# Transposing expert outputs at the edge of a tile, one tile later

## The diff under test

`back` no longer stands in the middle of a tile for tile t-2; it stands at the start of the step, ahead of `turn`, for tile t-3. ScalarE's `e_copy` keeps its place in the step and GpSimd's `give_back` its loop, both for tile t-3. The last two steps keep the old order for tiles 14 and 15, after tile 13 at the start of step 16. The high halves of the first expert's weights (`in_high(0, 0)`, `out_high(0, 0)`) are made after the first gelu of the residual MLP instead of ahead of the two `res_keep` copies.

```diff
--- before.py
+++ after.py
@@ -1088,6 +1088,8 @@
                 pe.wait_ge(r_kept, KEPT)
 
                 def step(t, e, k):
+                    if t <= NT and real(t - 3):
+                        back(t - 3)
                     if real(t + 1):
                         turn(t + 1, (k + 1) % 4)
                     for c in range(IC):
@@ -1100,7 +1102,7 @@
                             down(t - 1, e if k % 2 else e - 1, (k - 1) % 4, c)
                         if isinstance(t, int) and t == NT:
                             res_down(pe, EARLY, EARLY % 2, EARLY % 4, c)
-                        if c == 1 and real(t - 2):
+                        if c == 1 and t >= NT and real(t - 2):
                             back(t - 2)
 
                 schedule(pe, step)
@@ -1143,11 +1145,11 @@
                     act.activation(rows[:, b, j, 0:D], rows[:, b, j, 0:D], ACT.Copy, scale=coef_all[:, b, j, 3:4])\
                         .then_inc(y0_ready, 1)
 
-                in_high(0, 0)
-                out_high(0, 0)
                 res_keep(act, 0)
                 res_keep(act, 1)
                 res_gelu(act, EARLY, EARLY % 2, 0)
+                in_high(0, 0)
+                out_high(0, 0)
                 res_gelu(act, EARLY, EARLY % 2, 1)
                 s_norm(0, 0)
                 res_gelu(act, EARLY, EARLY % 2, 2)
@@ -1167,9 +1169,12 @@
                             out_high(e + 1, 1 - k // 2)
                         gelu(t, e, k, 1)
                     if isinstance(t, int) and t == NT:
+                        e_copy(t - 3, 1 - k % 2)
                         for c in range(2):
                             res_gelu(act, EARLY + 1, (EARLY + 1) % 2, c)
-                    if real(t - 2):
+                    if t < NT and real(t - 3):
+                        e_copy(t - 3, 1 - k % 2)
+                    if t >= NT and real(t - 2):
                         e_copy(t - 2, k % 2)
                     if real(t):
                         gelu(t, e, k, 2)
@@ -1206,7 +1211,9 @@
                 po.wait_ge(moe_zeroed, 64)
 
                 def step(t, e, k):
-                    if real(t - 2):
+                    if t <= NT and real(t - 3):
+                        give_back(t - 3, 1 - k % 2)
+                    if t >= NT and real(t - 2):
                         give_back(t - 2, k % 2)
 
                 schedule(po, step)
```

## The computation

```python
dispatched = jnp.einsum('sec,sm->ecm', dispatch, attn_out)
h = jax.nn.gelu(jnp.einsum('ecm,emi->eci', dispatched, inter_w) + inter_b[:, None, :], approximate=True)
expert_out = jnp.einsum('eci,eim->ecm', h, output_w) + output_b[:, None, :]
moe_out = jnp.einsum('sec,ecm->sm', combine, expert_out)
...
rh = jax.nn.gelu(attn_out @ res_inter_w + res_inter_b, approximate=True)
res_mlp_out = rh @ res_output_w + res_output_b
```

## Where the time went without the edit

| what | before |
|---|---|
| time, median of 3 runs | 410.09 us |
| the profiled execution's own time | 409.99 us |
| its span in the profile | 408.2 us |
| TensorE busy | 391.8 us (96%) |
| VectorE busy | 321.5 us (79%) |
| ScalarE busy | 309.0 us (76%) |
| GpSimd busy | 280.8 us (69%) |
| granted clock, mean | 0.993 |

### One profiled run, no edit

The page is one execution under the profiler, slowest core; times in us unless marked ns, Lnnn a source line. Parts: engine busy times, 40 slices in busy tenths (PEclk is TensorE's granted clock), DMA queues, the critical chain, the costliest instruction groups (busy, mean ns, idle before and its releaser), DMA issues. The chain is left out here.

```text
span 408.2 us, 8066 instructions
## 1 busy us (share of the span) xinstructions
PE 391.8 (96%) x2279; PEld 315.5 (77%) x2279; DVE 321.5 (79%) x1157; ACT 309.0 (76%) x641; POOL 280.8 (69%) x292
## 2 busy tenths in 40 slices
PE   8999999999999999999979999999999999999980
PEld 7667777777777777768968888888878999989870
DVE  4857877777778878786429999999995549988994
ACT  4887777788787777778959888888875878777561
POOL 2355788888888888765730577675756629999993
PEclk9999999999999999999999999999999999999997
DMA  7771254552112101400024132433211042333412
GB/s 236 260 266 52 80 182 176 181 171 63 50 55 59 46 22 32 136 5 9 11 85 137 55 110 61 126 118 84 69 40 46 15 129 82 126 104 118 129 65 78
DMA packets 27087, 39.48 MB, mean 97 GB/s; under 512 B 4719, under 2 KB 10862, under 8 KB 27043
## 3 DMA queue, kind: packets, MB, share of 16 engines
q1 hardware_dynamic: 22512, 34.58, 26.5%
q0 software_dynamic: 4096, 4.08, 3.4%
q10 hardware_dynamic: 434, 0.31, 0.3%
HBM read 22.16 MB, written 21.23 MB: 106 GB/s over the span
## 5 line engine op out<-in xcount | busy, mean ns | idle before, releaser
L1199 POOL DMA_INDIRECT moe_dram<-e_out,s_in x64 | 67.3, 1051 | 53.7 <-ACT e_out L1129 36.7
L255 POOL DMA_INDIRECT slots_dram<-rows,slot_all x64 | 63.3, 989 | 24.9 <-issue 16.9
L601 ACT ACTIVATE prob<-bank,nmax 128x512 f32<-128x512 f32 x64 | 43.2, 686 | 27.5 <-DVE nmax L723 27.4
L183 PEld LDWEIGHTS bank<-res_out,h 128*128 128x128 f32 x448 | 58.0, 191 | 4.6
L183 PE MATMUL bank<-res_out,h 128*128 128x128 f32 x448 | 58.8, 275 | 0.0
L172 ACT ACTIVATE h<-bank,vecs 128x512 f32<-128x512 f32 x64 | 42.6, 683 | 20.5 <-PE bank L167 20.5
L433 PE MATMUL bank<-probT,x_in 128*128 128x512 f32 x128 | 57.9, 594 | 0.2
L1118 ACT ACTIVATE h<-bank,vecs 128x512 f32<-128x512 f32 x64 | 44.0, 691 | 10.3 <-PE bank L1063 6.6
L1398 POOL TENSOR_SCALAR res<-y,mean,rs 128x128 f32<-128x128 f32 x56 | 48.1, 869 | 2.4 <-issue 2.0
L1240 DVE TENSOR_TENSOR hL<-h,hH 128x512 fp32r<-128x512 f32 x64 | 44.8, 700 | 2.2
L433 PEld LDWEIGHTS bank<-probT,x_in 128*128 128x128 f32 x128 | 24.0, 189 | 24.6 <-issue 23.5
(11 more groups left out here) (187 smaller groups left out, 1036.3 us busy)
## 6 DMA issues: line engine op xcount, KB each, us to landing
slots_dram<-empty_t SPq DMA_DIRECT2D x4, 1056.0 KB, 6.8
s_in<-slots_dram SPq DMA_DIRECT2D x16, 264.0 KB, 2.8
xt_in<-x_T SPq DMA_DIRECT2D x16, 256.0 KB, 3.0
x_in<-x_tok SPq DMA_DIRECT2D x16, 256.0 KB, 2.7
moe_dram<-zero_t SPq DMA_DIRECT2D x4, 1024.0 KB, 5.0
moe<-moe_dram SPq DMA_DIRECT2D x16, 256.0 KB, 3.1
out<-res SPq DMA_DIRECT2D x14, 256.0 KB, 2.0
wi_in<-inter_w SPq DMA_DIRECT2D x8, 256.0 KB, 3.1
```

The source lines that it names most:

```text
L183: mm = pe.matmul(R, h2[:, u, c, j * P:(j + 1) * P], res_out[:, c], start=False, stop=(c == IC - 1), skip_group_check=True)
L255: po.indirect_dma_start(out=slots_dram, out_offset=bass.IndirectOffsetOnAxis(ap=slot_all[:, b, j:j + 1], axis=0), in_=rows[:, b, j], in_of ...
L601: act.activation(prob[:, j], psum[j][:], ACT.Exp, bias=nmax[:, u, j:j + 1], accum_out=rsum[:, u, j:j + 1]).then_inc(prob_ready, 1)
L1199: po.indirect_dma_start(out=moe_dram, out_offset=bass.IndirectOffsetOnAxis(ap=s_in[:, t % RING, j, D:D + 1].bitcast(U32), axis=0), in_=e_o ...
```

## Timing with the edit

The kernel now needs 2.0% more time.

The changed kernel takes 418.44 us (median of 6 runs, 416.8 to 419.88) where the kernel before takes 410.14 us in the same comparison. The ratio is 1.0203, with a 95% interval from 1.0162 to 1.0244: slower by some 8 us. The forecast was 408.8 us with a range to 411.5.

What follows compares the result with a forecast made beforehand. TensorE was taken to bound the expert stage; dropping one 0.08 us return per tile for 13 of 16 tiles saves about 1.1 us, maybe 2, with high halves and tail at nothing: 408.8 us, range 405.5 to 411.5.

Steps and rivals of the forecast that it cites:

- The engine that bounds the stage: Expert stage, 250 to 270 us: TensorE bounds, busy all 20.00 us at clock 1.00; VectorE 19.45, ScalarE 16.87.
- Joining the two groups of transposes: Tile edge: output transposes run directly ahead of row transposes, dropping one return per tile; about 1.1 us, maybe 2.
- A return to wide matmuls: TensorE, after a transpose group: the next wide matmul's step is 0.32 us, not 0.24, so leaving transposes costs some 0.08.
- The danger seen in the single buffer of biased outputs: eT at the tile edge: ScalarE's add waits for the transposes, 0.4 us later, yet fits by 0.15 us.
- The outcome named as the strongest against the forecast: Bias add late by 0.3 us per tile: 13 tiles lose 4 us, less 1 us gained, 413 us; no separate chance.
- what changes is that the four output transposes no longer stand alone: Expert tile: no work added or removed; output transposes leave their place between two 512-wide matmuls for the tile's edge.
- The tail: The tail was priced at nothing, like the moved high halves.
- The moved high halves of the first expert's weights: High halves of the first expert, made later: priced at nothing.

## Afterwards

### Why the prediction was wrong

It forecast 408.8 us, and the kernel took 418.44 us, 2.0% slower than before. The main cause is that the outputs are scattered 5.4 us later, out of 6.4 us for a tile. Each of the six row buffers holds the rows of a tile and also the slot numbers by which GpSimd scatters that tile's outputs, so the rows of a tile could not be loaded until the scatters six tiles back had landed. TensorE then waited for rows at six tile edges, 5.99 us in all. With eight row buffers in the changed kernel, these waits went away and the ratio fell from 1.0203 to 1.0085. Eight buffers in the kernel before changed nothing (1.0015).

Point by point:

- **The engine that bounds the stage: right.** Between 250 and 270 us TensorE was busy for all 20.00 us before, and the granted clock was 1.00 before and after. What counted was whatever would make it wait.
- **Joining the two groups of transposes: right in sign, too large.** It was priced at 1.1 us, perhaps 2. With eight row buffers, where nothing is late, a tile takes 6.37 us instead of 6.41, and the stretch from the second turn of rows to the last turn of outputs 108.31 us instead of 108.74: 0.4 us. A return to wide matmuls is saved, priced at 0.08 us, but the second group starts 0.43 us after the first, where a wide matmul follows transposes after 0.35 us: these 0.08 us take the saving back.
- **The danger seen in the single buffer of biased outputs: there, and harmless.** ScalarE's add does wait, 0.49 us at 14 edges, near the 0.4 us forecast. TensorE doesn't: with eight row buffers the add ends at 241.26 us and the first down matmul starts at 241.45, a fit by 0.19 us where 0.15 was forecast. The outcome named as the strongest against the forecast, 413 us, was built on this; the time came out on that side, by another way.
- **The step that failed: "what changes is that the four output transposes no longer stand alone".** The sum followed the work to TensorE and ScalarE, and not on to what is done with it: it had no term for the scatters of the outputs or for the loads of the next rows. For tile 0, TensorE turned the outputs 2.33 us later, and ScalarE copied them 5.43 us later, since the copy kept its place in the step. Then come later scatters and a later release of the row buffer, which carries the scatters' slot numbers. The first scatter started 5.42 us later (226.87 to 232.29 us), and the load of tile 6 was issued 5.52 us later. That load had 4.4 us to spare (landed near 236.4, turned at 240.78), so it came too late. A late edge also makes the next outputs later, so the wait came back at six of the ten tiles that reuse a buffer. The trace of before had a row for it: the DMA queue of the loads waited for the scatters 10 times, 58.7 us in all. No compute engine waited for those loads then, after the first one of the stage, but only 4.4 us of slack stood in between.
- **The tail, priced at nothing: wrong.** Outputs held back a tile pile up at the end, where GpSimd mostly takes 1.28 us for each of four scatters a tile. The last one ended 10.0 us after the last turn of outputs instead of 7.3, and the residual stage, which loads only when all have landed, began later. Going back to the old order four steps earlier (at step 12), with eight buffers, shortened the traced stretch by 2.5 us and took the ratio from 1.0085 to 0.9992.
- **The moved high halves of the first expert's weights, priced at nothing: right.** With this move alone the kernel took 408.74 us, a ratio of 0.9996.

The sum, from one traced execution of each kernel, from the second turn of rows in the expert stage to the end: 195.77 us before and 205.27 after, 9.5 us more. Of it 7.7 us (205.27 - 197.61) went away with eight row buffers, 2.5 us more (197.61 - 195.09) with the early end, which is the return to the old order at step 12, and what is left is 0.7 us better than before (195.77 - 195.09), which the timed runs don't tell from zero. The waits alone are 5.99 us of the 7.7; most of the rest is the slower start of the transposes after each wait (0.42 us for a group instead of 0.35, and the gap that the wait's record leaves out). The ratios give the six row buffers a smaller share, some 4.8 us (0.0118 of 409), and, with the early end in both kernels, 6.4 us (1.0149 with six buffers against 0.9992 with eight). The share of the six row buffers is therefore known to a few microseconds, not closer.

A load waits not for the last scatter's instruction but for its landing: in the changed kernel the last scatter of tile 0 started at 236.42 us, its instruction ended at 237.51, and the load of tile 6 was issued at 239.13, 1.6 us after that end. The Trainium skill, DMA: Bandwidth & Descriptors, in the section Anatomy of one DMA — SWDGE (gpsimd) path, puts about 2.0 us of fixed cost on such a DMA, most of it the confirmation that the last byte has landed; this trace agrees in size, with 1.6 us from the end of the instruction and 2.7 us from its start, and does not split it.

### What to carry to other kernels

When a piece of work moves to a later place, follow it to its last reader, engine by engine: the shift can grow on the way (here from 2.3 us at the turn to 5.4 us at the copy), the buffers that are released at the end come free later by as much, and the slack of whoever refills them has to be larger than the shift. That slack is read as the landing of the refill against the moment of its use (here 4.4 us against a shift of 5.4), even where no compute engine waits, and a DMA queue's own wait rows say which release it hangs on. At the end of a stage the same shift leaves a backlog, so price it at the rate of the slowest engine that has to clear it.

### What the runs showed that was not expected

Two groups of four transposes, run one behind the other, cost no less than apart: with the return to wide matmuls 1.10 us (227.08 to 228.18) joined, and 1.10 us apart (0.67 and 0.66 us, less one ordinary step of 0.23 us between them). The tile as a whole became shorter by 0.04 us; where that comes from is not shown.

A ring that is too short by about 1 us of landing time did not cost 1 us once, nor at every tile: the wait was 1.41, 0, 0.72, 0.78, 0, 1.31, 0, 1.37, 0 and 0.40 us at tiles 6 to 15.
